# A three-layer kernel (experts, state-space mixer, experts) with its dummy TensorE multiplications taken out

### What does this kernel compute?

```python
x = x + 0.5 * ffn(layernorm(x))       # 8 experts, each token goes to one
x = x + mixer(layernorm(x))           # selective state-space layer
x = x + 0.5 * ffn(layernorm(x))

# ffn
route = softmax(x @ router_w + router_b)
max_prob, max_ind = max(route), argmax(route)
for e in range(8):
    a, g = split(x @ w1[e])           # 128 x 1024
    y = silu(a) * g @ w2[e]           # 512 x 128
    out = where(max_ind == e, y, out)
out = out * max_prob

# mixer
xc, z = split(x @ W_in)               # 128 x 512
xc = silu(causal_conv4(xc) + conv_b)
dt_r, Bm, Cm = split(xc @ W_x)
dt = softplus(dt_r @ W_dt + b_dt)
h = exp(dt * A) * h + (dt * xc) * Bm  # over 1024 steps, 16 states, 256 channels
y = (h * Cm).sum(states) + xc * D_skip
out = layernorm((y * silu(z)) @ W_out) * ln_g + ln_b
```

### What was edited?

The helper `keep_warm` and all its calls are removed: 8 + 6 + 16 + 24 dummies in the first expert layer, 16 + 4 + 4 + 8 + 14 + 5 + 6 + 5 in the mixer, 6 + 16 + 24 in the second expert layer. Nothing else changes; all waits stay.

```diff
-        def keep_warm(count, bank):
-
-            for _ in range(count):
-                nc.tensor.matmul(psum[:, bank, 0:P], ident[:], ident[:], start=True, stop=True)
...
             score(3)
-            keep_warm(6, 0)
             pe.wait_ge(f["chosen_ready"], 1)
...
             nc.tensor.matmul(psum[:, 5, 0:E * NT], earlier[:], flat, start=True, stop=True).then_inc(f["prefix_psum"], 1)
-            keep_warm(16, 0)
             pe.wait_ge(f["at_tile_ready"], 1)
...
             last.then_inc(f["info_psum"], 1)
-            keep_warm(24, 0)
             pe.wait_ge(f["tile_expert_ready"], 1)
...
                 pe.wait_ge(ident_ready, 1)
-                keep_warm(8, 4)
                 ffn_tensor(pe, FF[0], loaded_x)
...
             pe.wait_ge(M["dt_ready"], 1)
-            keep_warm(4, 2)
             turn_dtx(0, turned_bank[0])
             pe.wait_ge(M["dt_ready"], 2)
-            keep_warm(4, 4)
             turn_dtx(1, turned_bank[1])
...
             pe.wait_ge(M["dt_ready"], 3)
-            keep_warm(8, 6)
             turn_dtx(2, turned_bank[2])
...
             project(3)
-            keep_warm(14, Y_AT)
             pe.wait_ge(M["out_norm"]["std_ready"], B)
-            keep_warm(5, Y_AT)
             pe.wait_ge(M["out_norm"]["shift_ready"], B)
-            keep_warm(6, Y_AT)
             pe.wait_ge(M["out_norm"]["xn_odd"], TB + OUT_SCALAR)
-            keep_warm(5, Y_AT)
...
                 pe.wait_ge(loaded_m, 16 * M_LOADS)
-                keep_warm(16, 0)
```

### Where does the old version spend its time?

One profiled execution on the slowest core, in us unless ns is written; L12 is line 12 of the kernel. 1 busy time (PEld: TensorE's weight loads), 2 busy tenths in 40 slices (PEclk: granted clock), 3 DMA queues, 4 the chain that ended last, 5 costly groups with the idle time before them and its releaser, 6 DMA issues. The chain is left out here.

```text
span 447.5 us, 8736 instructions
## 1 busy us (share of the span) xinstructions
PE 398.6 (89%) x3096; PEld 364.8 (82%) x3096; DVE 323.2 (72%) x499; ACT 260.6 (58%) x485; POOL 252.8 (56%) x184
## 2 busy tenths in 40 slices
PE   7797899995898868999999899999999978998894
PEld 7786888985763458999998799998899878998894
DVE  4943445562798899999999999999878834454452
ACT  3222333340497986999999999998144033342330
POOL 5063556643001005999999999999700072666433
PEclk9888999999799979999999999999998896999699
DMA  7927771111300452444435444353170320111100
GB/s 217 322 42 237 241 280 38 42 31 32 94 0 8 101 83 21 165 124 145 152 122 168 123 147 149 120 169 114 66 312 1 98 49 19 43 42 45 37 25 23
DMA packets 42731, 47.48 MB, mean 106 GB/s; under 512 B 13313, under 2 KB 34370, under 8 KB 42178
## 3 DMA queue, kind: packets, MB, share of 16 engines
q1 hardware_dynamic: 39746, 40.80, 29.6%
q0 software_dynamic: 2944, 6.13, 5.5%
HBM read 37.38 MB, written 9.54 MB: 105 GB/s over the span
## 5 line engine op out<-in xcount | busy, mean ns | idle before, releaser
L866 POOL TENSOR_TENSOR w_sb<-phase,w_sb 128x1024 f32<-128x1024 f32 x62 | 144.8, 2407 | 34.8 <-DVE phase L942 34.8
L942 DVE TENSOR_TENSOR_SCAN phase<-phase,psum 128x1024 f32<-128x1024 f32 x64 | 142.2, 2272 | 2.8 <-PE psum L1091 2.5
L660 PE MATMUL psum<-phase 128*128 128x128 f32 x736 | 93.8, 283 | 0.0
L660 PEld LDWEIGHTS psum<-phase 128*128 128x128 f32 x736 | 90.0, 199 | 0.2
L388 POOL DMA_INDIRECT phase<-token_rows,token_row x46 | 47.8, 1040 | 63.4 <-DVE token_row L493 50.0
L1012 ACT ACTIVATE phase<-dtxT,B_cols 128x256 f32<-128x256 f32 x192 | 80.2, 503 | 0.3
L1109 PE MATMUL psum<-ident,w_sb 128*128 128x128 f32 x512 | 68.0, 276 | 3.7 <-DVE silu_z L935 0.9
L1022 ACT ACTIVATE phase<-dt,neg_A 128x1024 f32<-128x1024 f32 x64 | 70.0, 1143 | 0.0
L575 ACT ACTIVATE phase<-psum 128x512 f32<-128x512 f32 x46 | 27.4, 595 | 70.4 <-PE psum L660 51.0
L514 DVE TENSOR_TENSOR phase<-phase,psum 128x512 f32<-128x512 f32 x46 | 31.5, 685 | 47.0 <-remote 15.5
L1109 PEld LDWEIGHTS psum<-ident,w_sb 128*128 128x128 f32 x512 | 56.3, 141 | 10.0 <-POOL w_sb L866 8.1
(11 more groups left out here) (173 smaller groups left out, 402.5 us busy)
## 6 DMA issues: line engine op xcount, KB each, us to landing
w_sb<-c_rows SPq DMA_DIRECT2D x32, 512.0 KB, 3.9
w_sb<-ffn_w SPq DMA_DIRECT2D x16, 512.0 KB, 7.6
B_diag<-dt SPq DMA_DIRECT2D x4, 1024.0 KB
phase<-B_diag SPq DMA_DIRECT2D x32, 128.0 KB, 3.8
token_rows<-x_tok SPq DMA_DIRECT2D x8, 264.0 KB, 4.9
w_sb<-ffn_w SPq DMA_DIRECT2D x8, 256.0 KB, 7.4
x_tok<-attn_x SPq DMA_DIRECT2D x4, 256.0 KB, 4.2
x_tok<-x_rows SPq DMA_DIRECT2D x4, 256.0 KB, 3.9
```

What stands on the lines that cost most here:

```text
L660: last = nc.tensor.matmul(psum[:, 2 * k + part, c * P:(c + 1) * P], w1_tile[:, t % W1_RING, part * F + c * P:part * F + (c + 1) * P], xsT_ ...
L866: nc.gpsimd.tensor_tensor(hC[:, k % HC_RING, :], H[:, k % H_RING, :], C_sb[:, j % C_RING, :], ALU.mult).then_inc(M["hC_ready"], 1)
L942: nc.vector.tensor_tensor_scan(H[:, k % H_RING, :], dA[:, k % DECAY_RING, :], dBx_bank[k % SLOTS], 0.0, ALU.mult, ALU.add).then_inc(M["sca ...
```

### How fast was the old version?

| | |
|---|---|
| median of 3 runs | 446.58 us (446.38 to 446.59) |
| the profiled execution's own time | 449.23 us |
| its span | 447.5 us |
| TensorE multiplications, busy | 398.6 us (89%), 3096 instructions |
| of them the dummies (line 354) | 50.4 us, 324 instructions |
| VectorE busy | 323.2 us (72%) |
| ScalarE busy | 260.6 us (58%) |
| GpSimd busy | 252.8 us (56%) |

### What did the forecast say?

TensorE was taken to work in short bursts between waits on VectorE's routing chain or gathered rows. Terms of plus 2.5, 2.2, 3.5, minus 1 and 0 gave plus 7 us on 446.6: 453.5 us, range 449 to 459.

### Faster or slower?

Change in run time: +1.4%.

The kernel after takes 451.94 us (448.95 to 456.24, 10 runs); timed beside it, the kernel before takes 445.76 us (442.05 to 450.83, 10 runs). The ratio is 1.0135, 95% interval 1.0093 to 1.0178: slower by 6.0 us, between 4.1 and 7.9. Single runs of one kernel lie 2% and more apart, so what follows compares ratios, and stretches within traces, and not single times.

A forecast was written before the change was run, and what follows sets the result against it.

The forecast's parts named there:

- The exchange rate: TensorE's matrix instructions, wherever the clock falls: about 1.8 times as long at a granted clock of 0.50 as at 1.00.
- The first expert layer's front: Transposes and scores at the kernel's start: half of their 6 us at the low clock, plus 2.5 us.
- The mixer's start: First input multiplications and the transposes before them, feeding the convolution directly, now begin cold: plus 2.2 us.
- The dummies before the recurrence: In the mixer, ahead of work that VectorE bounds: removing them changes the time by 0.
- The second layer's front: Second expert layer's transposes and scores, awaited by VectorE, start after some 8 us of idling: plus 3.5 us.
- The first tiles of both layers: Both expert layers: tiles up to 1.8 us slower, but a stall follows; with first-layer dummies overrunning the rows, minus 1 us.
- The cover: Behind the first tiles of both expert layers: a stall of about 3 us in which TensorE waits anyway.
- The three fronts: Starts of first expert layer, mixer and second expert layer, forecast at plus 2.5, 2.2 and 3.5 us.

### Why was the prediction right, and where it was not?

The main cause of the 6.0 us is the half clock at which the second expert layer begins. Without the 30 dummies at the mixer's end TensorE idles 7.8 us, the granted clock falls to 0.50, and the layer's transposes and router scores, for which VectorE waits, take 3.65 and 6.83 us in place of 1.94 and 4.15. From the first transpose to the prefix multiplication, the small one that follows the routing choice, it is 13.1 us in place of 8.8. With only these 30 dummies put back, the ratio to the kernel before fell from 1.0135 to 1.0056 (1.0018 to 1.0094); with only them taken out of the kernel before, it was 1.0137 (1.0064 to 1.0210). That it is the clock and not idleness was seen with dummies that moved 8 columns and not 128: TensorE was then busy up to the layer but for about a microsecond, the clock fell to 0.50 all the same, and the transposes took 3.65 us. The Trainium skill, page "TensorE: Matmul & The Clock Gate", Part 1 (the HAM clock gate), says that the clock is halved or restored by how busy the engine has lately been; the trace agrees for the 7.8 us of idling, and the narrow dummies show that an engine which the profile calls 100% busy can be slowed too.

Point by point:

- The exchange rate, about 1.8 times as long at half clock, held: 3.65 for 1.94 us on transposes, 5.13 for 2.74 us on scores. For 32 scores in the second layer it was 6.83 for 4.15; at full clock throughout they take 3.64 us, as two traces show, so the clock dipped during them in the kernel before already (0.60 in the 2 us in which they end).
- The first expert layer's front was put at plus 2.5 us. Its prefix multiplication starts at 18.5 us without the 8 first dummies (18.41 to 18.55 in four traces) and at 15.06 to 16.98 with them: 2.7 us later on average. The size was right for the trace. How much reaches the end is open: with these dummies alone taken out of the kernel before the ratio was 1.0037 (0.9993 to 1.0082), with them alone put back into the kernel after 1.0139, no gain.
- The mixer's start was put at plus 2.2 us; the mixer up to its first output projection takes 203.6 to 204.0 us without its dummies and 202.5 to 202.6 with them: plus 1.3 us. The clock came back during the input multiplications, whose 8 instructions took 4.79 us and not twice 3.70. The dummies before the recurrence are inside this figure, so their term of 0 was at most 1.3 us off. What this costs in time was not measured by itself.
- The second layer's front was put at plus 3.5 us. It took 13.1 us in two traces without the 30 dummies and 10.1 in a third, 8.5 to 8.8 with them: plus 3.4 on average. By the times these dummies are worth 3.5 us when put back (an estimate from the two intervals: 1 to 6) and 6.1 (2.8 to 9.3) when taken out. This was the largest term, and it was right in mechanism and, as far as the noise lets one see, in size.
- The first tiles of both layers, and the dummies in line ahead of them, were put at minus 1 us. This is the step that failed, in sign. With the 6, 16 and 24 dummies of both layers alone taken out, the kernel before became slower by 0.51% (0.13 to 0.90), 2.3 us. The cover itself was there: the prediction had the slow first tiles hidden by a stall behind them, and they are. The stall ends when ScalarE goes on, 0.8 to 1.4 us after GpSimd's ninth gather in all eight traces and both layers, and in the second layer the first `w2` multiplication comes 23.9 to 24.1 us behind the prefix multiplication without these dummies and 24.2 and 24.3 us with them in two traces of three (first layer: 24.6 to 25.0 without, 24.6 to 25.5 with). But nothing is given back either. The first turn of the first layer comes 0.9 us earlier than in two of the three traces with the dummies, and by the first `w2` multiplication that is gone; the tile behind the stall keeps full clock (1.95 us, against 3.62 us for the same tile of the second layer in the kernel before), and the time shows no gain. In the third trace with the dummies TensorE hardly met the stall, and `w2` came after 21.3 us. Whether such cases, which no trace without the dummies has, make up the 2.3 us is not shown.

The three fronts, as averages over the traces, are 2.7 + 1.3 + 3.4, about 7.5 us where 8.2 were forecast, and the measured loss is 6.0 us (4.1 to 7.9). The prediction came to 7 us by taking 1 us off for the tiles, and there the runs show a loss. That the sum came out so near owes something to errors that cancel. The times of the kernels in which one group alone was taken out, 1.6, 2.3 and 6.1 us, add up to more than the 6.0 us of all together; their intervals are wide enough for that, so they rank the causes and do not share out the loss.

A second trap lay in comparing the two traces alone. From the second layer's first turn to the end, the kernel before had 86.84 us and the kernel after 83.42 us, as if 3.4 us had been regained. In six more traces, two of them with the same dummies there, that stretch took 80.3 to 82.3 us: the trace of before held stalls that other runs do not have.

### What carries over to other kernels?

A dummy multiplication is worth what the real work behind the wait saves by full clock, if another engine waits for that work: here 30 dummies in a 7.8 us gap were worth 3.5 us when put back and 6.1 us when taken out (2.8 to 9.3), since router scores sat on VectorE's path. Behind the routing no such worth could be traced, since the first tiles run into a stall that ends about a microsecond after GpSimd's gathers, whatever TensorE does. Look for the first burst behind every long TensorE gap, ask who waits for its last instruction, and before a stall is counted as cover or as a gain, see in several traces what ends it. The dummies that worked here move 128 columns; they should end before the wait does, as slow ones stand in line ahead of real work: 24 of them that began at a granted clock of 0.52 took 7.23 us and not 5.60, and held up the first tile's turn by about 1 us.

### What did the runs show of the hardware?

- Multiplications of 8 columns did not keep the clock here: in a stretch of 5 us that TensorE spent 100% busy on them the granted clock was 0.50, and 7 us of scores in the kernel after passed at 0.50 throughout.
- Whether the clock comes back in time varies for the same work. Behind 7.8 us of idling and the same 16 transposes, the 32 scores took 6.83 us in two traces and 3.80 us in one; at the kernel's start, behind the same 8 dummies, the last 24 scores took 2.74 us in two traces, and 3.64 and 4.50 us in two others.
- Transposes can bring the full clock back. With 16 of them and nothing else behind 7.78 us of idling, the granted clock went, in one of three traces, from 0.50 in one stretch of 2 us to 0.90 in the next, in which the scores began. The Trainium skill, page "TensorE: Matmul & The Clock Gate", Part 4 (PE-mode transpose), says, beside figures for bf16, that transposes do not engage the full clock, as they do not count as busy in the same way; here, with float32, the measurement differs and decides.
- The granted clock in the profile can read 1.00 at the start of a kernel while the engine runs at half rate. Without the first dummies 24 scores took 5.13 us and not 2.74, at 11 instructions in 2 us, with a granted clock of 1.00 in all of the first 16 us.
- ScalarE stalls at the end of a burst of gathers on GpSimd. In 16 of 16 starts of an expert layer it idled for 0.9 to 3.6 us and went on 0.8 to 1.4 us after the ninth gather had ended; what it waits for is not shown.
